# Sparse attention stage of a fused network: layer-norm statistics of slots 1 to 3 move, and the gate-times-up product of two parts is split over three engines

**Trace summary.** How to read it: one execution, slowest core, us unless ns; L and a number is a source line. 1 busy time by engine, 2 the same in 40 slices (tenths; PEclk the granted TensorE clock), 3 DMA queues, 4 the chain that set the end, 5 groups by cost and what they waited for, 6 DMA issues and landing times.

```text
span 831.5 us, 13505 instructions
## 1 busy us (share of the span) xinstructions
PE 683.4 (82%) x4164; PEld 544.4 (65%) x4164; DVE 588.4 (71%) x2172; ACT 359.0 (43%) x903; POOL 287.1 (35%) x367
## 2 busy tenths in 40 slices
PE   6997887999869999799599976876875676786968
PEld 5886877989848998764388854654664443453546
DVE  7988751113569896859620335999999999988783
ACT  1000353545445233135212125887784764674421
POOL 5104071513562000226400034665654544643300
PEclk9999997999999999979799998999997999998899
DMA  8902263767550437100024000000000001002020
GB/s 346 319 1 76 78 185 101 198 195 190 162 191 1 157 149 306 49 1 1 0 90 177 1 1 0 2 0 1 2 1 1 1 17 35 2 14 52 13 52 26
DMA packets 26853, 66.40 MB, mean 80 GB/s; under 512 B 2952, under 2 KB 11656, under 8 KB 24608
## 3 DMA queue, kind: packets, MB, share of 16 engines
q1 hardware_dynamic: 24736, 61.35, 22.8%
q0 software_dynamic: 2048, 4.20, 1.7%
HBM read 55.39 MB, written 10.14 MB: 79 GB/s over the span
## 4 chain that ended last, share of the span: by engine, by line
PE 54%; DVE 30%; issue 6%; ACT 6%; POOL 3%; DMA 1%; DVEq 0%; SPq 0%; ACTq 0%; POOLq 0%
PE PB L957 6%; PE PB L971 6%; PE PB L1304 5%; PE PB L1084 4%; PE PB L878 4%; DVE arena L2706 3%; PE PB L888 3%; DVE top L2717 3%; DVE top L2701 3%; DVE arena L2720 3%; PE PB L1391 2%; PE PB L1488 2%; PE PB L837 2%; DVE XT L2032 2%; ACT XT L1873 1%
## 5 line engine op out<-in xcount | busy, mean ns | idle before, releaser
L829 POOL TENSOR_TENSOR arena<-arena 128x512 f32<-128x512 f32 x64 | 81.4, 1272 | 111.6 <-ACT arena L1980 111.6
L1391 PE MATMUL PB<-ring 128*128 128x256 f32 x256 | 75.3, 421 | 18.6 <-ACT arena L1972 17.8
L1627 PE MATMUL PB<-w_first,arena 128*128 128x128 f32 x256 | 44.9, 303 | 47.9 <-POOL arena L829 47.7
L1677 ACT ACTIVATE arena<-PB,arena 128x128 f32<-128x128 f32 x212 | 60.3, 367 | 54.0 <-PE PB L957 54.0
L626 POOL TENSOR_TENSOR lnrs<-lnve,mhalf 128x4 f32<-128x4 f32 x20 | 20.6, 1028 | 179.0 <-DVE lnve L2018 174.8
L1980 ACT ACTIVATE arena<-arena,nmx 128x256 f32<-128x256 f32 x128 | 58.2, 506 | 52.1 <-DVE arena L2720 51.8
L1627 PEld LDWEIGHTS PB<-w_first,arena 128*128 128x128 f32 x256 | 31.7, 153 | 71.8 <-POOL arena L829 65.9
L1391 PEld LDWEIGHTS PB<-ring 128*128 128x128 f32 x256 | 47.6, 206 | 30.7 <-issue 16.7
L957 PE MATMUL PB<-arena 128*128 128x128 f32 x424 | 59.3, 284 | 9.6 <-DVE arena L2231 5.0
L957 PEld LDWEIGHTS PB<-arena 128*128 128x128 f32 x424 | 53.1, 197 | 12.4 <-issue 6.5
L971 PE MATMUL PB<-ring,arena 128*128 x424 | 59.1, 284 | 1.7 <-ACT arena L1677 1.6
(11 more groups left out here) (332 smaller groups left out, 1610.0 us busy)
## 6 DMA issues: line engine op xcount, KB each, us to landing
arena<-in_experts_dram SPq DMA_DIRECT2D x53, 258.0 KB
ring<-in_taps_dram SPq DMA_DIRECT2D x7, 1792.0 KB
ring<-in_taps_dram SPq DMA_DIRECT2D x8, 1536.0 KB
arena<-comb_rows SPq DMA_DIRECT2D x6, 512.0 KB, 6.0
w_later<-in_later_dram SPq DMA_DIRECT2D x1, 2964.0 KB, 14.4
arena<-rows_there SPq DMA_DIRECT2D x11, 256.0 KB, 4.0
rows_back<-arena SPq DMA_DIRECT2D x11, 256.0 KB
ring<-in_second_dram SPq DMA_DIRECT2D x1, 2048.0 KB, 18.6
```

What stands on the lines that cost most here:

```text
L829: g.tensor_tensor(PR[c % 2], E1[c % 2], E2[c % 2], ALU.subtract).then_inc(sub_ready, 1)
L1391: last = mm(PB[c % 2][:, q * 256:q * 256 + 256], QM[c // 2 % 3][:, o + P * q:o + P * q + P], Kc[:, N * s + HW * j:N * s + HW * j + HW], st ...
L1627: last = tr(PB[3][:, kt * 256 + q * P:kt * 256 + q * P + P], PR[c % 2][:, q * 256 + kt * P:q * 256 + kt * P + P], ident)
L1677: last = A(H[u % 3][:, hc * P:hc * P + P], PB[u % 3][:, hc * P:hc * P + P], ACT.Gelu, bias=WB[u % 4][:, HID + hc:HID + hc + 1])
```

**Timings so far.**

| | before |
|---|---|
| median of 3 runs | 837.48 us |
| the profiled execution's own time | 833.62 us |
| its span in the trace | 831.5 us |
| PE / DVE / ACT / POOL busy over the span | 82% / 71% / 43% / 35% |
| DVE busy, slices 26 to 36 of 40 (about 520 to 748 us), in tenths | 9 9 9 9 9 9 9 9 9 9 8 |
| POOL TENSOR_TENSOR 128x512 from SBUF (L829), mean of 64 | 1272 ns |
| ACT copy of 128x512 from PSUM (L1638), mean of 20 | 597 ns |

**Task.**

```python
# third layer: attention over tokens t, 8 heads, 256 tokens per image
logits = einsum('bmd,bpd->bmp', q * scale, k)
_, idx = top_k(logits, 16)                 # per row, 16 of 256
attn   = softmax(einsum('bmd,bmkd->bmk', q * scale, k_sel))
t      = t + (attn @ v_sel) @ wo_w.T + wo_b
...
# fourth layer, last block: shared expert and 8 routed ones, hidden 64
gate = silu(einsum('nd,edh->enh', x, W_gate))
up   = einsum('nd,edh->enh', x, W_up)
y    = einsum('enh,ehd->end', gate * up, W_down)
out  = einsum('ne,end->nd', combine, y) + shared(x)
```

**Patch.** The `part_stats(5, ...)` of slots 1 to 3 move from units 0, 10 and 20 to a place ahead of the first unit, behind the residual addition of each slot. In parts 0 and 1 the second VectorE operation of each gated product goes: ScalarE copies the up product from PSUM times 0.5 into a new buffer `UPC`, and GpSimd multiplies the two. TensorE waits for the reads of both banks in place of the finished product. The multiplications by the combination weights (`combine`) stay on VectorE.

```diff
+        UPC = [piece(512) for _ in range(2)]
+        gate_read = (km_ready, 2 * SLOTS)
+        up_copied = (q1_ready, SLOTS)
 # GpSimd
+            def gated(k, i):
+                c = 5 * k + i
+                pool.wait_ge(*at(gate_read, c + 1))
+                pool.wait_ge(*at(up_copied, c + 1))
+                g.tensor_tensor(GU[k][i], SG[c % 2], UPC[c % 2], ALU.mult).then_inc(gu_ready, 1)
             def follow(k, d):
...
+                if k < 2 and d in (29, 31, 33, 35, 37):
+                    gated(k, (d - 29) // 2)
 # TensorE, gates
                     elif i > 0:
-                        pe.wait_ge(gu_ready, 5 * k + i)
+                        pe.wait_ge(*at(gate_read, 5 * k + i))
+                        pe.wait_ge(*at(up_copied, 5 * k + i))
 # ScalarE, gate_tanh
                     .then_inc(tanh_done, 1)
+                if k < 2:
+                    act.wait_ge(upp_done, c + 1)
+                    A(UPC[c % 2], gate_banks(k, i)[1][:], ACT.Copy, scale=0.5).then_inc(up_copied[0], 1)
 # VectorE, ahead of the first unit
             for s in range(1, SLOTS):
                 add_l2(s)
+                part_stats(5, range(TILES * s, TILES * s + TILES))
 # VectorE, gated
                 dve.wait_ge(tanh_done, c + 1)
+                if k < 2:
+                    v.scalar_tensor_tensor(sg, sg, 1.0, gate, ALU.add, ALU.mult).then_inc(gate_read[0], 1)
+                    return
                 link(v.scalar_tensor_tensor(sg, sg, 1.0, gate, ALU.add, ALU.mult))
                 dve.wait_ge(upp_done, c + 1)
...
 # VectorE, the loop over units
-                for s in range(1, SLOTS):
-                    if c == 10 * (s - 1):
-                        part_stats(5, range(TILES * s, TILES * s + TILES))
```

**Forecast.** The prediction took VectorE to bound the kernel from the first attention unit on; 3.2 + 3.4 + 1.4 + 1.0 - 1.5 = 7.5 us off the median of 837.48 gave about 829.5 us, 8 in 10 between 824 and 835.

**After the run.** Run time went down by 0.91%.

The changed kernel takes 829.52 us (median of 20 runs, 825.79 to 835.63) against 837.81 us (median of 20 runs, 832.04 to 844.06) of the kernel before. The ratio is 0.9909, with a 95% interval of 0.9888 to 0.9930: 7.6 us less, within 5.9 to 9.4 us. (The ratio is taken over all the runs; the two medians alone are 8.3 us apart.) The profiled execution took 828.61 us and has a span of 826.7 us.

What follows compares the result with a forecast made beforehand.

Steps and rivals of the forecast that it cites:

- VectorE sets the pace from the first attention unit on: From the first attention unit on: VectorE busy 19.62 of 20 us, so work leaving its queue shortens the run nearly one for one.
- The statistics of three slots are worth 3.2 us, hidden in the wait for the first logits: Ahead of the first unit: three slots' statistics, 3.2 us, move into VectorE's 9.3 us wait and count in full.
- Part 0's five operations are worth 3.4 us, all in units that VectorE bounds: Part 0's gated products: five VectorE operations of 0.69 us go, in units that VectorE bounds, saving 3.4 us.
- Part 1 is worth 1.4 us in its two attention units and 1 us behind them: Part 1's gated products: 1.4 us saved in two VectorE-bound units, 1 us in all for three products after the last unit.
- GpSimd's ten multiplies give back 1.5 us by collisions: Where GpSimd works beside VectorE: ten more multiplies stretch some combinations and roundings from about 0.7 to 1.38 us, costing 1.5 us.
- The engines that take over the work have room: Where part 0 has its gated products: ScalarE busy 9.59 and GpSimd 7.27 of 20 us, so both have room.

**Why the prediction was right in its total, and what became of its parts.**

The forecast was 829.5 us, 7.5 us less; measured were 829.52 us and a ratio of 0.9909, 7.6 us less (5.9 to 9.4). The main cause of the gain is the move of the statistics: alone it made the kernel 4.5 us faster (ratio 0.9946, 0.9925 to 0.9967), as VectorE, which is busy nearly all of the attention units, has 3.3 us less to do in them (89.89 to 86.59 us in units 0 to 28). The split of the products alone made it 2.6 us faster (ratio 0.9969, 0.9945 to 0.9993); forecast for it were 4.3 us. By the middle values the first half brought 1.3 us more than forecast and the second 1.7 us less, and the two misses cancel. Both forecasts lie in their intervals, so neither miss is shown to be more than noise; that the total agrees to a tenth of a microsecond is luck.

**VectorE sets the pace from the first attention unit on.** Held. In units 0 to 28 VectorE is busy 89.89 of 92.16 us before and 86.60 of 87.47 us after.

**The statistics of three slots are worth 3.2 us, hidden in the wait for the first logits.** Held, as far as the runs can tell. They end at 500.5 us, and VectorE waits 7.90 us more. Units 0 to 28 became 4.7 us shorter between the two traces (92.16 to 87.47 us), 3.3 us of it VectorE's work and 1.4 us its waits. But the waits are hardly the statistics': the kernel with the products split alone, which does the same work there as the kernel before, took 90.72 us, and most of the difference is unit 24, which took 5.69 us at a clock of 0.77 in the one and 4.73 us at full clock in the other. Against 90.72 us the move is worth 3.25 us, the forecast. Why the timed middle value is 4.5 us stays open; its interval goes from 2.8 to 6.3 us.

**Part 0's five operations are worth 3.4 us, all in units that VectorE bounds.** This was too high in the traces. With the statistics moved and part 0 alone split the kernel took 0.9923 of the time before, 1.9 us less than with the statistics alone, but that difference is uncertain by some 3 us each way, so the time doesn't decide. The traces do by unit. Where the split is in, the second, third and fourth product's units (46, 48 and 50) are 0.9, 0.7 and 0.4 us shorter than in the kernel before, 2.0 us where 2.1 us were forecast. The fifth (unit 52) stayed, 5.51 to 5.50 us: as the product's second operation left, the combination behind it moved up beside an addition of GpSimd and took 1.39 instead of 0.69 us. The first (unit 44) grew from 5.60 to 7.64 us, because its gate matmuls met the lower clock:

```profile
659.29 2.05 PE L1485 MATMUL PB<-XN,w_later 128*128 128x512 f32 x2
...
662.01 0.69 DVE L2653 SCALAR_TENSOR_TENSOR arena<-arena,PB 128x512 f32<-128x512 f32 x1 [2.12 <-ACT arena L1909]
```

In the kernel before these rows read:

```profile
662.01 1.10 PE L1473 MATMUL PB<-XN,w_later 128*128 128x512 f32 x2
...
663.78 0.69 DVE L2636 SCALAR_TENSOR_TENSOR arena<-arena,PB 128x512 f32<-128x512 f32 x1 [0.87 <-ACT arena L1897]
```

That growth is not the split's doing. With the statistics moved alone, and all products made as before, unit 44 took 7.90 us, also at a low clock:

```profile
655.17:663.07 7.90, 7.69 (x28) 4.99 (x26) 4.75 (x18) 3.19 (x8) 2.22 (x4) 0.66 0.00 0
```

At that clock VectorE waits for the tanh in this unit, so it doesn't bound it, and the operation taken off it is worth 0.3 us there (7.90 to 7.64 us) and not 0.7.

**Part 1 is worth 1.4 us in its two attention units and 1 us behind them.** The first term was too small: against the kernel with part 0 alone split, splitting part 1 made units 60 to 63 2.1 us shorter (16.03 to 13.97 us). (The further 1.1 us by which these units are shorter than in the kernel before came with the statistics moved alone.) The gain behind them isn't seen. That stretch was 1.2 us longer (80.70 to 81.88 us), but a kernel with part 1's products as before took 82.87 us there, so one trace of each doesn't settle the sign. What repeats is that VectorE's busy time in it rose by about 1 us, from 54.4 to 55.5 us, although three operations of 0.69 us had gone. Three things are seen there. The removed operation had stood inside a wait for GpSimd's standard deviation, which grew from 2.27 to 3.56 us. ScalarE's copy stood ahead of the last unit's second exponential, which began at 748.31 us though its input was ready at 747.78 us. And GpSimd's products stretched VectorE's rounding and combinations.

**GpSimd's ten multiplies give back 1.5 us by collisions.** The direction held, and the size was probably too small. Without them (the gate left out of the product) the kernel took 0.9861 (0.9828 to 0.9893) of the time before instead of 0.9909, some 4 us less, with both intervals 1 to 7 us; the traces show 2.2 us of it, all behind unit 63. The mechanism was only half right: a part of the new collisions, that of unit 52 among them, is with old work of GpSimd, and stays when the multiplies go: the twelve large combinations took 796 ns on average before, 1014 after, and still 923 without the multiplies. The Trainium skill, in "SBUF — State Buffer" (section "SBUF: two separate sides"), says that VectorE and GpSimd share a pair of ports as an exclusive lock: whichever starts first holds it for its whole instruction, and VectorE needs it in a 2-port mode, or with two SBUF inputs while GpSimd reads SBUF too. The traces agree: the products' first operation, which reads PSUM, takes 683 ns in both kernels, the combination with two SBUF inputs 0.69 or about 1.4 us, and the tiny operation of 0.17 us took 1.24 us, until GpSimd's product was over.

**The engines that take over the work have room.** This was too bold, and is the step with the most to teach. It rested on busy shares, 9.59 of 20 us for ScalarE and 7.27 for GpSimd. Doubling GpSimd's multiplies made the kernel 11 us slower than the changed one (ratio 1.0043 against 0.9909) for about 13 us of work, and doubling ScalarE's copies 10 us slower (1.0031 against 0.9909) for 6 us. Had there been room beyond the work moved, both would have been near zero. What the first ten copies themselves cost, no run shows. What holds for GpSimd is seen in the trace: stretched VectorE operations (4.8 us between units 44 and 63), and its queue on the path before the down matmuls, where TensorE waited 2.70 us for the doubled product. For ScalarE the trace shows 4.4 us in two units whose gate matmuls ran at a clock of 0.76 and 0.58, which the copies may or may not have brought about, and 1.1 us in unit 50, where GpSimd's subtraction now met VectorE's rounding; the rest isn't explained.

**What to carry to other kernels.**

Work that moves into a wait of the bounding engine, ahead of the stretch that it bounds, is worth its full time there: 3.25 us between two traces at the same work otherwise, for 3.2 us moved. Work that moves to another engine in the same stretch was worth less than its duration here, 2.6 us (0.6 to 4.6) for 6.9 us taken off VectorE: look at which operations then stand beside each other, at what stands behind the new work in the other engine's queue, and whether the operation that goes away stood in front of a wait. An engine's idle share didn't tell its room here. Doubling the work that moved does tell, with one run, whether there is room for more of it; what the first portion costs is told by leaving it out. And a difference between two traces belongs to a change only if it isn't there between two kernels that do the same in that stretch.

**What the hardware showed that I had not expected.**

- The granted clock differed with work that isn't TensorE's. In units 0 to 28 TensorE has the same 387 matmuls in all kernels. With the statistics among the units its mean clock was 0.91 (kernel before, and products split alone), with the statistics moved it was 0.98 in all six profiles that have them there, and the matmuls' busy time was 65.3 instead of 70.9 and 70.8 us. The levels are 1.2 and 2.4 GHz, and this is their mixture over the stretch. VectorE bounds there, so little of the difference reaches the time.
- Where it does reach the time, it can look like an effect of the change. Unit 24 took 5.69 us at 0.77 in the kernel before and 4.73 us at 1.00 in the kernel with the products split alone, with the same work in both. Unit 44 took 5.60 us at 1.00 in the kernel before, and 7.16 to 7.90 us at 0.57 to 0.66 in the seven other profiles, whichever half of the change they had.
- A VectorE operation on 128x2 elements can take 1.24 instead of 0.17 us when a GpSimd multiply of 128x512 starts 0.07 us ahead of it: 1.07 us lost, more than the 0.7 us that the large combination of unit 52 loses, which started 0.43 us behind GpSimd's operation.
- GpSimd is stretched as well: its ten products took 1359 ns on average and up to 1.71 us, where its subtractions take 1271 ns.
